# Three vector operations of channel mixing and similarity attention moved to ScalarE, TensorE and GpSimd

## The diff under test

Channel mixing's relu and square run on ScalarE, ahead of the gate, and no longer on VectorE. Similarity's row part `x @ w1` becomes a one-column product on TensorE out of the turned rows, into the bank of the turn; the column of `w1` is made once on VectorE at tick 60 from the broadcast row and the identity, and the bias joins in the subtraction behind the minimum. Rows times mix run on GpSimd at stage 18 and no longer on VectorE at stage 20.

```diff
--- before.py
+++ after.py
     "cm": dict(
-        RSTD=2, NORMED=0, TURN=2, COPY=3, MIX=4, ACTIVATE=7, OUT=8, UPDATE=8, RELU=6),
+        RSTD=2, NORMED=0, TURN=2, COPY=3, MIX=4, ACTIVATE=6, OUT=8, UPDATE=8),
     "bi": dict(
...
-        COPY_MIX=17, FEATURE=20, OUT=23, UPDATE=28, TURN_P=9, COPY_P=10, SUM=14, TURN_MIX=16, X_PART=6, SPREAD=8,
+        COPY_MIX=17, FEATURE=18, OUT=23, UPDATE=28, TURN_P=9, COPY_P=10, SUM=14, TURN_MIX=16, SPREAD=8,
...
@@ -1216,7 +1216,11 @@
         if g:
 
             act.wait_ge(mix_product, g.n + 1)
+            nc.scalar.activation(relu_t[:, :], k_of, ACT.Relu).then_inc(relu_done, 1)
             act.wait_ge(relu_done, g.n + 1)
+            if g.n >= 2:
+                act.wait_ge(v_product, g.n - 1)
+            nc.scalar.activation(key_t[:, g.parity, :], relu_t[:, :], ACT.Square).then_inc(key_done, 1)
             if g.n >= 2:
                 act.wait_ge(mixed_done, g.n - 1)
             nc.scalar.activation(gate[:, g.parity, :], r_of, ACT.Tanh, scale=0.5).then_inc(gate_done, 1)
@@ -1228,15 +1232,6 @@
             if g.n >= 2:
                 dve.wait_ge(turned, g.n - 1)
             norm.rows_on_vector(dve, xn[:, g.parity, :], x, g.n).then_inc(xn_done, 1)
-        g = step.group(RELU)
-        if g:
-
-            dve.wait_ge(mix_product, g.n + 1)
-            nc.vector.tensor_scalar(relu_t[:, :], k_of, 0.0, None, ALU.max).then_inc(relu_done, 1)
-            dve.wait_ge(relu_done, g.n + 1)
-            if g.n >= 2:
-                dve.wait_ge(v_product, g.n - 1)
-            nc.vector.tensor_tensor(key_t[:, g.parity, :], relu_t[:, :], relu_t[:, :], ALU.mult).then_inc(key_done, 1)
         g = step.group(UPDATE)
         if g:
 
@@ -1271,8 +1266,8 @@
     x_t = mem.sbuf("x_t", [P, GROUPS, P])
     sim_rows = mem.sbuf("sim_rows", [P, 2, P])
     negated = shared["bi_negated"]
-    x_w1 = mem.sbuf("x_w1", [P, 2, D])
-    x_part = mem.sbuf("x_part", [P, GROUPS])
+    w1_diagonal = mem.sbuf("w1_diagonal", [P, D])
+    w1_column = shared["bi_w1_column"]
     neg_max = mem.sbuf("neg_max", [P, GROUPS])
     neg_row_max = mem.sbuf("neg_row_max", [P, GROUPS])
     probs = mem.sbuf("probs", [P, GROUPS, KEYS])
@@ -1292,6 +1287,7 @@
     x_mean_t = mem.sbuf("x_mean_t", [P, 2, P])
     x_bias = mem.sbuf("x_bias", [P, 2, D])
     xt_bank, sim_bank, pt_bank, max_bank, mix_bank, mixt_bank, mean_bank, o_bank = banks
+    x_part = xt_bank[:, P:P + 1]
     (prepared, xn_done, turned, sim_rows_done, x_copied, x_part_done, sim_done, min_done, exped,
      inverted, row_max_done, p_turned, p_copied, max_spread, top_done,
      own_exped, sum_inverted, weights_done, last_part_done, mix_product, mix_done,
@@ -1306,10 +1302,25 @@
         nc.vector.tensor_scalar(negated[:, 0:1], column("bi_w2"), -1.0, None, ALU.mult).then_inc(prepared, 1)
         nc.vector.tensor_scalar(negated[:, 1:2], column("bi_w3"), -1.0, None, ALU.mult).then_inc(prepared, 1)
 
+    def turn_w1(dve):
+
+        dve.wait_ge(shared["rest_loaded"], shared["rest_count"])
+        nc.vector.tensor_tensor_reduce(w1_diagonal[:, :], const["identity"], row("bi_w1"), 1.0, 0.0,
+                                       ALU.mult, ALU.add, w1_column[:, 0:1]).then_inc(prepared, 1)
+
     def gpsimd(pool, step):
         g = step.group(RSTD)
         if g:
             norm.rstd_on_gpsimd(pool, g.n, shared["minus_half"])
+        g = step.group(FEATURE)
+        if g:
+
+            pool.wait_ge(mix_copied, g.n + 1)
+            pool.wait_ge(x_copied, g.n + 1)
+            if g.n >= 2:
+                pool.wait_ge(o_product, g.n - 1)
+            nc.gpsimd.tensor_tensor(x_mix_t[:, g.parity, :], x_t[:, g.n, :], mix_t[:, g.parity, :],
+                                    ALU.mult).then_inc(x_mixed, 1)
         g = step.group(BIAS)
         if g:
 
@@ -1325,7 +1336,9 @@
             pe.wait_ge(xn_done, g.n + 1)
             if g.n >= 1:
                 pe.wait_ge(x_copied, g.n)
-            else:
+                pe.wait_ge(row_max_done, g.n)
+            else:
+                pe.wait_ge(prepared, 3)
                 bank_freed(pe, "xt")
             nc.tensor.transpose(xt_bank[:, 0:P], xn[:, g.n, :], const["identity"]).then_inc(turned, 1)
         g = step.group(SIM)
@@ -1341,6 +1354,8 @@
                                       keys_t[:, (g.n * BG + b) * KEYS:(g.n * BG + b + 1) * KEYS],
                                       start=True, stop=True)
             mm.then_inc(sim_done, 1)
+            pe.wait_ge(x_copied, g.n + 1)
+            nc.tensor.matmul(x_part, x_t[:, g.n, :], w1_column[:, :], start=True, stop=True).then_inc(x_part_done, 1)
         g = step.group(SPREAD)
         if g:
 
@@ -1459,13 +1474,6 @@
         g = step.group(NORMED)
         if g:
             norm.rows_on_vector(dve, xn[:, g.n, :], x, g.n).then_inc(xn_done, 1)
-        g = step.group(X_PART)
-        if g:
-
-            dve.wait_ge(xn_done, g.n + 1)
-            nc.vector.tensor_tensor_reduce(x_w1[:, g.parity, :], xn[:, g.n, :], row("bi_w1"), 1.0,
-                                           row("bi_b"), ALU.mult, ALU.add,
-                                           x_part[:, g.n:g.n + 1]).then_inc(x_part_done, 1)
         g = step.group(MINIMUM)
         if g:
 
@@ -1473,8 +1481,9 @@
             nc.vector.tensor_reduce(neg_max[:, g.n:g.n + 1], sim_bank[:, 0:KEYS], AXIS_X, ALU.min).then_inc(min_done, 1)
             dve.wait_ge(min_done, g.n + 1)
             dve.wait_ge(x_part_done, g.n + 1)
-            nc.vector.tensor_tensor(neg_row_max[:, g.n:g.n + 1], neg_max[:, g.n:g.n + 1],
-                                    x_part[:, g.n:g.n + 1], ALU.subtract).then_inc(row_max_done, 1)
+            nc.vector.scalar_tensor_tensor(out=neg_row_max[:, g.n:g.n + 1], in0=neg_max[:, g.n:g.n + 1],
+                                           scalar=row("bi_b"), in1=x_part, op0=ALU.subtract,
+                                           op1=ALU.subtract).then_inc(row_max_done, 1)
         g = step.group(TOP)
         if g:
 
@@ -1520,14 +1529,6 @@
                 dve.wait_ge(o_product, g.n - 1)
             nc.vector.tensor_tensor(x_mean_t[:, g.parity, :], mean_bank[:, 0:P], x_t[:, g.n, :],
                                     ALU.mult).then_inc(x_meaned, 1)
-        g = step.group(FEATURE)
-        if g:
-
-            dve.wait_ge(mix_copied, g.n + 1)
-            if g.n >= 2:
-                dve.wait_ge(o_product, g.n - 1)
-            nc.vector.tensor_tensor(x_mix_t[:, g.parity, :], x_t[:, g.n, :], mix_t[:, g.parity, :],
-                                    ALU.mult).then_inc(x_mixed, 1)
         g = step.group(UPDATE)
         if g:
             dve.wait_ge(o_product, g.n + 1)
...
-    ends = {"xt": [(x_copied, GROUPS)], "sim": [(exped, GROUPS)], "pt": [(p_copied, GROUPS)],
+    ends = {"xt": [(x_copied, GROUPS), (row_max_done, GROUPS)], "sim": [(exped, GROUPS)], "pt": [(p_copied, GROUPS)],
-        POOL_PREPARE, DVE_PREPARE = 19, 12
+        POOL_PREPARE, DVE_PREPARE, TURN_W1 = 19, 12, 60
...
+                if tick == TURN_W1:
+                    bi_turn_w1(dve)
```

More of the change, by code:

```diff
@@ L1127, in channel_mix @@
 def channel_mix(nc, mem, shared, banks, timing, norm, next_norm, bank_freed):
-    RSTD, NORMED, TURN, COPY, MIX, ACTIVATE, OUT, UPDATE, RELU = TICKS["cm"].values()
+    RSTD, NORMED, TURN, COPY, MIX, ACTIVATE, OUT, UPDATE = TICKS["cm"].values()
     x, const, weight, column = (shared[k] for k in ("x", "const", "weight", "column"))
@@ L1265, in similarity_attention @@
     (RSTD, NORMED, TURN, COPY, SIM, MINIMUM, EXP, TOP, TOKEN, WEIGH, MIX, MEAN, COPY_MIX, FEATURE, OUT, UPDATE,
-     TURN_P, COPY_P, SUM, TURN_MIX, X_PART, SPREAD, LAST_PART, BIAS, MEAN_ROWS) = TICKS["bi"].values()
+     TURN_P, COPY_P, SUM, TURN_MIX, SPREAD, LAST_PART, BIAS, MEAN_ROWS) = TICKS["bi"].values()
     x, const, weight, column, row = (shared[k] for k in ("x", "const", "weight", "column", "row"))
@@ L1540, in similarity_attention @@
     phase = Phase(timing, max(TICKS["bi"].values()) + 1, gpsimd=gpsimd, tensor=tensor, scalar=scalar, vector=vector)
-    ends = {"xt": [(x_copied, GROUPS)], "sim": [(exped, GROUPS)], "pt": [(p_copied, GROUPS)],
+    prepares = (prepare, turn_w1)
+    ends = {"xt": [(x_copied, GROUPS), (row_max_done, GROUPS)], "sim": [(exped, GROUPS)], "pt": [(p_copied, GROUPS)],
             "max": [(top_done, GROUPS)], "mix": [(mix_done, GROUPS)], "mixt": [(mix_copied, GROUPS)],
             "mean": [(x_meaned, GROUPS)], "o": [(x_updated, GROUPS)]}
-    return phase, prepare, ends
+    return phase, prepares, ends
 def gelu_block(nc, mem, shared, banks, timing, norm, next_norm, bank_freed, inner):
@@ L1982, in program @@
                  for i, k in enumerate(("xa", "sa", "cm", "bi", "wa", "gelu", "moe"))]
+        shared["bi_w1_column"] = mem.sbuf("bi_w1_column", [P, 1])
         shared.update(ones=ones, masked_out=masked_out, minus_half_set=minus_half_set)
@@ L2022, in program @@
         share = late.sbuf("share", [P, GROUPS, EXPERTS + 1])
-        bi, bi_prepare, bi_end = similarity_attention(
```

(1 more changed line is left out.)

## What the kernel has to compute

```python
def channel_mixing(x, W_r, W_k, W_v, mu_r, mu_k):
    x_prev = concatenate([zeros, x[:, :-1]], axis=1)
    xr = mu_r * x + (1 - mu_r) * x_prev
    xk = mu_k * x + (1 - mu_k) * x_prev
    r = sigmoid(xr @ W_r.T)
    return r * (square(relu(xk @ W_k.T)) @ W_v.T)

def similarity_attention(x, ctx, w1, w2, w3, b_sim, W_qv, b_qv):
    sim = (x @ w1)[:, :, None] + (ctx @ w2)[:, None, :] + einsum("bid,bjd->bij", x * w3, ctx) + b_sim
    mix = einsum("bij,bjd->bid", softmax(sim, axis=2), ctx)
    mean = einsum("bi,bid->bd", softmax(max(sim, axis=2), axis=1), x)[:, None, :]
    return concatenate([x, mix, x * mix, x * mean], axis=-1) @ W_qv + b_qv
```

## Where the time went without the edit

| what | value |
|---|---|
| time, median of 3 runs | 172.57 us (170.9 to 173.8) |
| the profiled execution's own time | 171.15 us |
| its span (slowest core) | 169.4 us |
| spans of the 8 cores | 166.1 to 169.4 us |
| busy: TensorE products | 150.1 us, 89% |
| busy: VectorE | 127.9 us, 76% |
| busy: ScalarE | 110.3 us, 65% |
| busy: GpSimd | 59.2 us, 35% |
| chain of waits, by engine | PE 63%, DVE 18%, ACT 8%, issue 7%, POOL 3% |

### Its profile

How to read it: one execution, slowest core, us unless ns; L and a number is a source line. 1 busy time by engine, 2 the same in 40 slices (tenths; PEclk the granted TensorE clock), 3 DMA queues, 4 the chain that set the end, 5 groups by cost and what they waited for, 6 DMA issues and landing times.

```text
span 169.4 us, 5203 instructions; the slowest of 8 cores (166.1 to 169.4 us)
## 1 busy us (share of the span) xinstructions
PE 150.1 (89%) x1808; PEld 119.3 (70%) x1808; DVE 127.9 (76%) x511; ACT 110.3 (65%) x343; POOL 59.2 (35%) x112
## 2 busy tenths in 40 slices
PE   7998999999999998588589879889999687989992
PEld 7876677777777666466466656679988566779992
DVE  1499677888879863767759899997776756578994
ACT  3269698889988986057756365556787656575440
POOL 1343850918830503130023432247622556320000
PEclk9999999999999999789879999999999999999999
DMA  5986999899200000000000000000000000000011
GB/s 148 236 180 147 304 301 346 242 210 288 117 6 0 4 0 6 0 0 4 2 4 0 2 4 0 0 6 4 0 4 0 4 0 0 8 0 0 0 35 31
DMA packets 5227, 11.19 MB, mean 66 GB/s; under 512 B 593, under 2 KB 3409, under 8 KB 5074
## 3 DMA queue, kind: packets, MB, share of 16 engines
q1 hardware_dynamic: 4626, 10.40, 21.8%
q10 hardware_dynamic: 576, 0.46, 1.0%
HBM read 10.60 MB, written 0.26 MB: 64 GB/s over the span
## 4 chain that ended last, share of the span: by engine, by line
PE 63%; DVE 18%; ACT 8%; issue 7%; POOL 3%; DVEq 0%; POOLq 0%; ACTq 0%
PE all_banks L414 8%; PE all_banks L458 5%; PE all_banks L443 5%; PE all_banks L897 5%; PE all_banks L1862 5%; PE all_banks L1876 4%; PE all_banks L470 4%; PE all_banks L428 3%; PE all_banks L540 3%; PE all_banks L913 2%; PE all_banks L886 2%; PE all_banks L921 2%; PE all_banks L969 2%; PE all_banks L949 1%; PE all_banks L1606 1%
## 5 line engine op out<-in xcount | busy, mean ns | idle before, releaser
L586 ACT ACTIVATE xa_probs<-xa_masked,xa_neg_max 128x257 f32<-128x257 f32 x64 | 31.8, 502 | 0.5 <-DVE xa_neg_max L606 0.5
L606 DVE CUSTOM_DVE_ANT_0 xa_masked<-all_banks,xa_mask 128x257 f32<-128x257 f32 x64 | 24.5, 421 | 7.4 <-PE all_banks L458 6.6
L570 ACT ACTIVATE xa_probs_t<-all_banks 128x512 f32<-128x512 f32 x32 | 18.9, 590 | 8.1 <-PE all_banks L414 7.4
L414 PE MATMUL all_banks<-all_constants,xa_probs 128*128 128x128 f32 x128 | 20.2, 280 | 1.3 <-ACT xa_probs_t L570 1.0
L414 PEld LDWEIGHTS all_banks<-all_constants,xa_probs 128*128 128x128 f32 x128 | 13.9, 142 | 5.4 <-issue 4.1
L1862 PE MATMUL all_banks<-late_x_t,all_matrices 128*128 128x256 f32 x40 | 11.9, 388 | 0.5 <-ACT moe_gate L1891 0.5
L586 ACT ACTIVATION_READ_ACCUMULATOR xa_probs<-xa_masked,xa_neg_max 128x1 f32 x64 | 12.3, 191 | 0.0
L390 POOL TENSOR_TENSOR xa_own_inv<-xa_inv_den,all_constants 128x512 f32<-128x512 f32 x4 | 4.2, 1048 | 22.9 <-DVE xa_inv_den L747 22.9
L458 PE MATMUL all_banks<-xa_k_t,xa_q_blocks 32*128 32x257 f32 x128 | 11.5, 426 | 0.2
L1876 PEld LDWEIGHTS all_banks<-all_matrices,moe_hidden 128*128 128x128 f32 x72 | 10.4, 191 | 0.8
L897 PE MATMUL all_banks<-all_matrices,attention_xn_t 128*128 128x128 f32 x64 | 10.4, 316 | 0.3 <-ACT attention_v_blocks L1010 0.3
(11 more groups left out here) (250 smaller groups left out, 382.2 us busy)
## 6 DMA issues: line engine op xcount, KB each, us to landing
all_matrices<-in_matrices_dram SPq DMA_DIRECT2D x1, 2756.5 KB, 18.8
all_keys<-in_ctx_rows_dram SPq DMA_DIRECT2D x4, 512.0 KB, 16.0
all_keys_t<-in_ctx_t_dram SPq DMA_DIRECT2D x3, 514.0 KB, 11.5
xa_mask<-in_mask_dram SPq DMA_DIRECT2D x3, 514.0 KB, 11.9
all_rows<-in_rows_dram SPq DMA_DIRECT2D x1, 320.5 KB, 18.9
all_keys_t<-in_ctx_t_dram ACTq DMA_DIRECT2D x2, 128.5 KB, 3.3
all_keys_t<-in_ctx_t_dram SPq DMA_DIRECT2D x2, 128.5 KB, 4.3
xa_mask<-in_mask_dram SPq DMA_DIRECT2D x1, 257.0 KB, 5.7
```

The lines of the kernel that those rows point to most:

```text
L414: mm = nc.tensor.transpose(turned[:, at:at + P], probs[s % 2][:, 2 * part + i, c * P:(c + 1) * P], const["identity"])
L570: nc.scalar.activation(probs_t[s % 2][:, 2 * part:2 * part + 2, :, :].rearrange("p i c k -> p (i c k)"), turned, ACT.Copy).then_inc(p_copi ...
L586: last = nc.scalar.activation(probs[s % 2][:, i, :], masked[s % 2][:, i, :], ACT.Exp, bias=neg_max[:, s, i:i + 1], scale=-1.0, accum_out=d ...
L606: nc.vector.tensor_tensor_reduce(masked[s % 2][:, i, :], scores[i][:, 0:KEYS], mask_add[:, s * KEYS:(s + 1) * KEYS], 1.0, BIG, ALU.add, AL ...
```

## On the chip

New time over old: 1.041, so slower.

The changed kernel takes 178.89 us (median of 4 runs, 177.78 to 190.42) against 171.99 us of the kernel before (median of 4): ratio 1.041, 95% interval 1.035 to 1.047, so some 7 us slower. Ratios here leave disturbed executions out and medians don't, so a ratio need not be the quotient of two medians. The profiled execution took 179.12 us; its slowest core spans 177.3 us, its fastest 172.5.

A forecast was written before the change was run, and what follows sets the result against it. VectorE was taken to bound 94.6 to 111.5 us; each 4.3 us period loses about 1.0 there and gains 0.5 on ScalarE's ring, net 0.3 to 0.4, 1.3 for four groups: 172.57 to 171.3 us, range 169.2 to 173.3.

The forecast's parts named there:

- adverse case: Relu and square wait on ScalarE in every group, TensorE queues behind; 0.9 us four times, clock falling: 176.5 us; over 2% slower: 0.05.
- The gain that was forecast: Net saving per group from a period of 4.3 us: 0.3 to 0.4 us, 1.3 us for four groups.
- the stretch: 94.6 to 111.5 us, where the change acts and the chain of waits was said to run almost wholly over VectorE.
- Its relief: VectorE loses relu, square, row part and rows times mix: 1.2 us end to end, about 1 us per group in the chain.
- a ring over ScalarE and TensorE: Mix rows, turn, copy, similarity rows' copy, similarity product, minimum, next mix rows; relu and square add about 0.5 us per group.

## Afterwards

### Why the prediction was wrong

171.3 us was forecast, 1.3 us under the 172.57 of the kernel before; it came out at 178.89 us, 4.1% slower. The main cause: rows times mix, at its new stage, stand ahead of a later group's reciprocal root in GpSimd's in-order queue, so the root, and VectorE's rows that need it, wait for an early group's mix.

**What failed: "GpSimd is idle enough to take rows times mix, and its result is needed only five ticks later."** Both halves are true and neither matters. GpSimd is busy 34% of the span, and the operation takes 456 ns there against 305 on VectorE. But an instruction that waits holds up all behind it. Rows times mix of group 0 were queued at tick 98 and need the copy of the turned mix. The reciprocal root of group 2 was queued at tick 101 and had its input already, and VectorE's normalised rows of group 2 need that root. So VectorE stood still until the mix of a group two places ahead had gone over VectorE, TensorE, ScalarE and GpSimd: 2.65 us before group 2 and 4.02 before group 3 on the slowest core, 5.1 us together on a core with full clock, where the kernel before lists no such wait. The prediction asked when the result of the moved operation is needed; it had to ask what stands behind it in its new queue, and when that is needed. The place in the ticks was in the diff, and the trace of before had the times: that root started at 101.35 us, and the mix of group 0 was copied only at 103.42.

The Trainium skill states the rule, in "TensorE: Matmul & The Clock Gate", section "Architectural detail: the array is 16× 32×32, not 1× 128×128": each of the processors inside GpSimd works through its queue strictly first in, first out. The trace agrees: the root had its moments 3.1 us before it started, right behind an instruction that had waited 4.25 us.

**That this order is the main cause is shown.** With rows times mix moved alone, the kernel is 3.1% slower (interval 2.6 to 3.7%). With everything changed but that one operation put back on VectorE it is level with the kernel before (ratio 1.000, 0.995 to 1.004). With everything changed and that operation still on GpSimd, but four stages later and so behind the root, it is level too (0.998, 0.995 to 1.001).

**The clock made the loss larger.** The forecast had the clock fall only in its adverse case. TensorE was left with 2.16 us of work in 4.00, and from 107 us on its granted clock was 0.50 on the slowest core, the lower of its two levels, 1.2 GHz. Cores of one execution tell the two shares apart by ScalarE's copies of the similarity rows, one per group. From the first to the fourth the kernel before needs 12.7 us. In the changed kernel core 1, which kept a clock of 1.00 from 105 to 120 us, needs 16.3, and core 6, the slowest, with 0.54 there, needs 18.6. Behind the fourth copy the kernel before and core 1 both need 61 us to the end, and core 6 needs 63.4. So the order alone costs 3.6 us, and the lower clock 2.3 us in these groups and some 2.4 behind them. Less the 0.3 us by which core 6 reached its first copy earlier (95.28 us, before 95.61), that is the 7.9 us between the slowest spans (169.4 and 177.3 us), to the rounding. The lower clock hits six of the eight cores, and the slowest core sets the time. With TensorE's idle time filled by products that nobody reads, all 8 cores kept 1.00 in the execution that was traced. The groups that had been 8.50 us apart came 6.07 apart, with the wait for the root still there. What that gives in the whole time stayed unclear, as that chip scattered too much. The Trainium skill's page "TensorE: Matmul & The Clock Gate", section "Part 1: The HAM clock gate (the "warmup" mystery)", has the clock follow how busy TensorE has lately been, and the filled kernel agrees. Why cores 1 and 5 kept their clock, with as little work in that stretch, stays open.

**The gain that was forecast, 0.3 to 0.4 us per group, wasn't there either.** That VectorE bounds the stretch was right. Its relief was put at about 1 us per group; with rows times mix behind the root VectorE's busy time fell by 3.2 us over the whole span (127.9 to 124.7), 0.8 per group. That a ring over ScalarE and TensorE would then bound was right too, but its period was mis-sized. In that kernel the similarity copies of four groups spread over 13.0 us, before over 12.7, where 1.3 us less had been put. Relu and square were charged as 0.5 us more on the ring in every group. But they stood between TensorE's mixing product and its next turn already, on VectorE: that way took 1.27 and 1.29 us before, and over ScalarE 1.10 us in one group and 1.60 in the next, where relu had to wait behind another copy in ScalarE's queue. That one period grew from 4.50 to 4.97 us; the two others shrank by 0.1 each. The one-column product held TensorE for 0.31 us, where 0.2 was estimated. Relu and square alone on ScalarE measured 0.998 (0.994 to 1.002).

**The adverse case** had relu and square wait for ScalarE's earlier work in every group, this ring growing by 0.9 us four times, and the clock falling in the gaps, for 176.5 us. Such a wait is there, in one period of three, and it costs 0.5 us that the other periods partly give back. The time that it named is near by luck: the ring that did grow runs over GpSimd. Only the falling clock came as it said, in gaps of another origin.

### What to carry to other kernels

Before an operation moves to an idle engine, write down that engine's queue around its new place: for each instruction behind it, is it ready earlier than the moved one, and who waits for it? If a later group's early work (here a reciprocal root of 0.57 us) comes behind an earlier group's late work, the groups are coupled over all engines; place the moved operation behind it, which here took one number. And relief of the busiest engine is worth only the distance to the next ring. Work out that ring with the moved operations in it, group by group: which of them were on it already, and what stands ahead of them in their new queue.

### What the runs showed of the hardware

A stall of a few us on TensorE cost more than itself. In the stretch from 103 to 107 us the slowest core did 2.16 us of TensorE work in 4.00, and then ran its products at half clock; core 1, with 2.22 us in the same window, kept the full clock. The stall cost core 1 3.6 us over four groups, and the slowest core some 4.7 us more by its clock. The same program on the same chip at the same point thus gives one or the other, core by core, and the slowest core had the worse: six of eight fell to a mean between 0.54 and 0.77 from 105 to 120 us. A product with one column is hardly cheaper on TensorE than one with 128: with the order mended, and so at full clock, each of its two passes took 260 ns in the mean, against 275 for the pass of a 128-column product, and both together held the chain for 0.31 us, where two passes with 128 columns behind others of their kind held it for 0.22.
